# Counts laid node by node within a half, instead of block by block, in PSUM and in the one-hot columns of a graph network kernel

## The diff under test

The PSUM window of a half, before 13 (or 12) blocks of 38 nodes, becomes 38 nodes of 13 (or 12) blocks: the element of node w and block b moves from b*38+w to w*13+b (w*12+b in the aft half). A count product's 11 nodes by 13 blocks are then one run of 143 elements, where they were 13 runs of 11. The one-hot columns are numbered to match, half by half. ScalarE's copy reads PSUM with a step of 13 (12) elements in its inner loop and writes `A` as before. The relation counts, 19 columns in one run before, are written with a step of 12 elements. The register's offset is in nodes, so it counts 13 or 12 elements instead of one. VectorE's preparation gets three more operations for each of its two parts: whether the block is in the aft half, a correction, and its subtraction.

```diff
@@ -39,7 +39,8 @@
 
 TYPE_W = 19
 TYPE_COL = (0, 5, 12, 19)
-REL_C = (BLOCKS - 1 - HALVES[1].start) * GROUP_W
+FORE, AFT = (half.stop - half.start for half in HALVES)
+REL_BLOCK = AFT - 1
 
 LAST_BASE = N - 13
 WIDTH = LAST_BASE + GROUP_W
@@ -253,8 +254,8 @@
 
         whole = A[:].rearrange("p b w -> p (b w)")
         lists = whole.bitcast(I32).rearrange("p (b w) -> p b w", b=BLOCKS)
-        src_i, dst_i, type_i, block_i, first_i, start_i, offset_i = (
-            lists[:, block, WIDTH // 2 - TILES:WIDTH // 2] for block in range(7))
+        src_i, dst_i, type_i, block_i, first_i, start_i, offset_i, aft_i = (
+            lists[:, block, WIDTH // 2 - TILES:WIDTH // 2] for block in range(8))
 
         later = hot[:, 0:2].rearrange("p s h c t -> p (s h c t)").bitcast(F32)
         weights_later = later[:, 0:4 * D].rearrange("p (k d) -> p k d", d=D)
@@ -347,10 +348,10 @@
         def window(group, half):
             count = HALVES[half].stop - HALVES[half].start
             return ps[:, 2 * (group % RING) + half, 0:count * GROUP_W].rearrange(
-                "p (b w) -> p b w", w=GROUP_W)
+                "p (w b) -> p w b", b=count)
 
         def relations(group):
-            return ps[:, 2 * (group % RING) + 1, REL_C:REL_C + GROUP_W]
+            return window(group, 1)[:, :, REL_BLOCK]
 
         def projected(c):
             count = CHUNK if c < CHUNKS - 1 else P
@@ -954,7 +955,8 @@
                     if group:
                         act.wait_ge(copied[half], group)
                     nc.scalar.copy(A[:, HALVES[half], bass.ds(bases[group % 8], GROUP_W)],
-                                   window(group, half)).then_inc(copied[half], 1)
+                                   window(group, half).rearrange("p w b -> p b w")
+                                   ).then_inc(copied[half], 1)
                 for c in range(1, CHUNKS):
                     if PROJECTED[c] == group:
                         high_bits(c)
@@ -1004,8 +1006,7 @@
                     :, tile % GROUP // PAIR, at:at + width, tile % PAIR]
 
             def blocks_of(tile, half):
-                return row(tile, M_AT, TILE_C).rearrange("p (b w) -> p b w", w=TILE_W)[
-                    :, HALVES[half], :]
+                return row(tile, M_AT + (0, FORE * TILE_W)[half], (FORE, AFT)[half] * TILE_W)
 
             def count(group, places):
                 at = [slice(0, TILE_W)] + [bass.ds(value, TILE_W) for value in places]
@@ -1014,7 +1015,7 @@
 
                 def blocks(half, t):
                     return nc.tensor.matmul(
-                        window(group, half)[:, :, at[t]], row(tiles[t], LOW_AT, P),
+                        window(group, half)[:, at[t], :], row(tiles[t], LOW_AT, P),
                         blocks_of(tiles[t], half), start=group == half == t == 0,
                         stop=t == GROUP - 1, skip_group_check=True)
 
@@ -1031,8 +1032,8 @@
                     if group:
                         pe.wait_ge(copied[half], group)
                     nc.tensor.matmul(
-                        window(then, half)[:, :, 0:1], row(tiles[-1], LOW_AT, P),
-                        next_hot[:, group // NEXT % 2, HALVES[half], group % NEXT].unsqueeze(2),
+                        window(then, half)[:, 0, :], row(tiles[-1], LOW_AT, P),
+                        next_hot[:, group // NEXT % 2, HALVES[half], group % NEXT],
                         start=True, stop=False, skip_group_check=True)
 
                 pe.wait_ge(v_hot, hot_made(group))
@@ -1285,10 +1286,10 @@
             def ready_made(part):
 
                 return {name: 1 + STEPS * part + k + 1 for k, name in enumerate(
-                    ("start", "from_base", "next_node", "block", "offset", "row", "placed",
-                     "next_block", "second_row"))}
-
-            STEPS = 9
+                    ("start", "from_base", "next_node", "block", "aft", "offset", "row", "placed",
+                     "lead", "next_block", "second_row", "moved"))}
+
+            STEPS = 12
 
 
             def find_base(part, span):
@@ -1322,6 +1323,11 @@
                 nc.vector.tensor_scalar(by_tile(block_i)[:, span], by_tile(src_i)[:, span],
                                         P.bit_length() - 1, None, ALU.arith_shift_right
                                         ).then_inc(prep, 1)
+
+            def find_aft(part, span):
+                dve.wait_ge(prep, ready_made(part)["block"])
+                nc.vector.tensor_scalar(by_tile(aft_i)[:, span], by_tile(block_i)[:, span],
+                                        HALVES[1].start, None, ALU.is_ge).then_inc(prep, 1)
 
             def find_offset(part, span):
                 dve.wait_ge(prep, ready_made(part)["from_base"])
@@ -1339,9 +1345,24 @@
             def find_placed(part, span):
                 dve.wait_ge(prep, ready_made(part)["offset"])
                 nc.vector.scalar_tensor_tensor(by_tile(edge[:, PLACED, :])[:, span],
-                                               by_tile(block_i)[:, span], float(TILE_W),
-                                               by_tile(offset_i)[:, span], ALU.mult, ALU.add
+                                               by_tile(offset_i)[:, span], float(FORE),
+                                               by_tile(block_i)[:, span], ALU.mult, ALU.add
                                                ).then_inc(prep, 1)
+
+            def find_lead(part, span):
+
+                nc.vector.scalar_tensor_tensor(by_tile(aft_i)[:, span],
+                                               by_tile(offset_i)[:, span],
+                                               -float(FORE * (TILE_W - 1)),
+                                               by_tile(aft_i)[:, span], ALU.add, ALU.mult
+                                               ).then_inc(prep, 1)
+
+            def find_moved(part, span):
+                dve.wait_ge(prep, ready_made(part)["lead"])
+                nc.vector.tensor_tensor(by_tile(edge[:, PLACED, :])[:, span],
+                                        by_tile(edge[:, PLACED, :])[:, span],
+                                        by_tile(aft_i)[:, span], ALU.subtract
+                                        ).then_inc(prep, 1)
 
             def find_next_block(part, span):
 
@@ -1369,18 +1390,21 @@
             find_place(0, first_span)
             find_next_node(0, first_span)
             find_block(0, first_span)
+            find_aft(0, first_span)
             find_offset(0, first_span)
             find_row(0, first_span)
             find_placed(0, first_span)
+            find_lead(0, first_span)
             find_next_block(0, first_span)
             find_second_row(0, first_span)
+            find_moved(0, first_span)
             dve.wait_ge(type_step, 2)
-            dve.wait_ge(prep, ready_made(0)["second_row"])
+            dve.wait_ge(prep, ready_made(0)["moved"])
             dve.wait_ge(constants, 6)
 
             def one_hots(group, count):
                 if group == FIRST:
-                    dve.wait_ge(prep, ready_made(1)["second_row"])
+                    dve.wait_ge(prep, ready_made(1)["moved"])
                     dve.wait_ge(type_step, 4)
                 slot, made = hot_slot(group), count * PAIRS
                 rows = hot[:, slot:slot + count].rearrange("p s h c t -> p (s h) c t")
@@ -1689,15 +1713,18 @@
                     find_next_node(1, other_span)
                 elif group == 11:
                     find_block(1, other_span)
+                    find_aft(1, other_span)
                 elif group == 12:
                     find_offset(1, other_span)
                 elif group == 13:
                     find_row(1, other_span)
                 elif group == 14:
                     find_placed(1, other_span)
+                    find_lead(1, other_span)
                     find_next_block(1, other_span)
                 elif group == 15:
                     find_second_row(1, other_span)
+                    find_moved(1, other_span)
                 if group in LOWS:
                     low_bits(LOWS[group])
                 if group == 4:
```

## The program it belongs to

```python
edge_index = jnp.stack([src, dst])
# first layer: relation-aware mean of messages
rel_vec = rel_emb[rel_ids]
msg = (node_states[src] + rel_vec) @ W_msg.T + b_msg
agg = jax.ops.segment_sum(msg, dst, num_segments=n_nodes)
agg = agg / jnp.maximum(deg, 1.0)[:, None]
# node_states @ W_self.T + b_self + agg, then layernorm(x + ...)
...
# second layer: twice this, with h * sigmoid(h) between
agg = segment_mean(x[src], dst, num_nodes)
agg @ W_l.T + b + x @ W_r.T
# then layernorm(x + ...)
```

## Baseline

| | |
|---|---|
| median of 3 runs | 329.79 us (328.31 to 329.84) |
| profiled execution | 328.83 us, span 327.1 us |
| TensorE (PE) busy | 317.3 us (97%), 3878 products |
| VectorE (DVE) busy | 225.7 us (69%) |
| ScalarE (ACT) busy | 167.1 us (51%) |
| granted TensorE clock, mean of the span | 0.999 of full speed |
| 40 to 160 us of the span | PE 39.5 to 40.0, ACT 32.0 to 33.4, DVE 35.8 to 36.9 of each 40 us |

### Profiler output for the unedited kernel

One profiled execution on the slowest core, in us unless ns is written; L12 is line 12 of the kernel. 1 busy time (PEld: TensorE's weight loads), 2 busy tenths in 40 slices (PEclk: granted clock), 3 DMA queues, 4 the chain that ended last, 5 costly groups with the idle time before them and its releaser, 6 DMA issues.

```text
span 327.1 us, 10217 instructions
## 1 busy us (share of the span) xinstructions
PE 317.3 (97%) x3878; PEld 244.9 (75%) x3878; DVE 225.7 (69%) x531; ACT 167.1 (51%) x370; POOL 5.0 (2%) x20
## 2 busy tenths in 40 slices
PE   4999999999999999999999999999999999999994
PEld 2999999999999999999974554554564545545663
DVE  7999979989989989988687954404408246145154
ACT  2888767789688798797722331321322311211212
POOL 6000000000000000000000000000000000000000
PEclk9999999999999999999999999999999999999999
DMA  6300000000000000000021111111011112220111
GB/s 217 114 4 2 2 4 10 2 4 10 4 3 9 3 5 8 3 7 6 6 64 26 24 27 28 24 27 24 8 22 28 26 24 58 52 57 26 34 45 37
DMA packets 22086, 8.87 MB, mean 27 GB/s; under 512 B 16671, under 2 KB 21652, under 8 KB 22036
## 3 DMA queue, kind: packets, MB, share of 16 engines
q1 hardware_dynamic: 21748, 8.10, 10.2%
q10 hardware_dynamic: 288, 0.07, 0.1%
HBM read 3.02 MB, written 1.60 MB: 14 GB/s over the span
## 4 chain that ended last, share of the span: by engine, by line
PE 94%; ACT 2%; issue 1%; DVE 1%; POOL 1%; ACTq 0%; DVEq 0%; POOLq 0%
PE ps L1118 40%; PE ps L1096 20%; PE ps L1016 19%; PE ps L1191 4%; PE ps L1172 4%; PE ps L1068 2%; PE ps L1148 2%; PE ps L1023 1%; PE ps L1033 1%; ACT counts L956 1%; POOL iota L819 1%; PE ps L1203 1%; PE ps L1053 0%; ACT scaled L899 0%; DVE stats L1524 0%
## 5 line engine op out<-in xcount | busy, mean ns | idle before, releaser
L1118 PE MATMUL ps<-counts,table 128*128 128x512 f16 (+3 forms) x785 | 134.0, 329 | 0.0
L956 ACT CAST counts<-ps 128x494 f32 x208 | 107.0, 576 | 26.2 <-PE ps L1016 25.0
L1118 PEld LDWEIGHTS ps<-counts,table 128*128 128x128 f16 x785 | 63.9, 97 | 65.1 <-issue 0.4
L1016 PE MATMUL ps<-hot 128*128 128x143 f16 (+1 forms) x832 | 88.8, 231 | 0.4 <-issue 0.4
L1096 PE MATMUL ps<-table,counts 128*128 128x128 f16 x1200 | 81.9, 219 | 0.0
L1016 PEld LDWEIGHTS ps<-hot 128*128 128x128 f16 x832 | 71.2, 100 | 1.5 <-issue 0.5
L1096 PEld LDWEIGHTS ps<-table,counts 128*128 128x128 f16 x1200 | 67.8, 97 | 0.0
L1413 DVE TENSOR_TENSOR hot<-iota,edges 128x2200 f16<-128x2200 f16 (+1 forms) x53 | 67.7, 1278 | 0.0
L1023 PE MATMUL ps<-window_hot,hot 128*128 128x19 f16 x416 | 57.6, 178 | 0.0
L1406 DVE TENSOR_TENSOR hot<-iota,edge_rows 128x1536 f16<-128x1536 f16 (+1 forms) x53 | 49.8, 939 | 1.9 <-PE ps L1053 1.8
L1023 PEld LDWEIGHTS ps<-window_hot,hot 128*128 128x128 f16 x416 | 40.9, 99 | 0.2
(11 more groups left out here) (130 smaller groups left out, 214.9 us busy)
## 6 DMA issues: line engine op xcount, KB each, us to landing
edge_rows<-table SPq DMA_TRANSPOSE x54, 2.3
table<-x_turned SPq DMA_DIRECT2D x1, 832.0 KB, 6.6
out<-new_first SPq DMA_DIRECT2D x3, 256.0 KB, 2.5
table<-x_turned SPq DMA_DIRECT2D x1, 512.0 KB, 4.7
out<-hot SPq DMA_DIRECT2D x2, 256.0 KB
window_hot<-table SPq DMA_TRANSPOSE x23, 2.3
iota<-table SPq DMA_TRANSPOSE x21, 2.4
counts<-counts SPq DMA_DIRECT2D x6, 53.0 KB
```

The source lines that it names most:

```text
L956: nc.scalar.copy(A[:, HALVES[half], bass.ds(bases[group % 8], GROUP_W)], window(group, half)).then_inc(copied[half], 1)
L1016: return nc.tensor.matmul(window(group, half)[:, :, at[t]], row(tiles[t], LOW_AT, P), blocks_of(tiles[t], half), start=group == half == t ...
L1118: last = nc.tensor.matmul(ps[:, sums_bank(q), 0:nodes], table[:, b, which, :], A[:, b, at:at + nodes], start=b == which == 0, stop=b + 1 = ...
```

## A guess before measuring

The prediction took TensorE to bound the counting stage, with ScalarE and VectorE waiting for it. It set 1.3 us saved by the products against 1.0 us paid for VectorE's operations and forecast 329.4 us, between 325.8 and 333.5.

## Timing with the edit

The changed kernel takes 330.40 us (median of 20 runs, 329.17 to 330.80); the kernel before took 328.83 us in 20 runs beside it (328.31 to 330.31). The medians lie further apart, 1.57 us, because each kernel's runs fall into two clusters 1.1 to 1.2 us apart, of which the lower holds 13 of 20 runs before and 9 of 20 after; like cluster against like cluster, the change costs 0.7 to 0.8 us.

A forecast was written before the change was run, and what follows sets the result against it.

The forecast's parts named there:

- The cost before group 16: VectorE's three added operations before group 16: about 1.0 us, 0.3 of it slack, so up to 0.6 us more.
- The cost at the start: Three small VectorE operations before the first one-hot, about 0.4 us, for which TensorE's first group waits.
- The gain of the products: TensorE's 832 count products: dense writes give back about 3 ns each, at most 2.5 us; half counted, 1.3 us.
- an even guess in the prediction: Short write runs, or else strided one-hots or register offsets, slow the count products; so half of 2.5 us was counted.
- The copy: ScalarE's 208 stepped copies of 576 ns: 10% longer would cost nearly nothing, with 26 us of waiting for TensorE.
- The strongest way to the other side: TensorE's queue: six register steps a group, 30 ns each, 19 us unhidden; a fifth taken, 333 us; over 0.5% slower: 0.31.

## Looking back

### Why the prediction was wrong

The main cause of the result, 0.3% slower, is the three operations that VectorE got in each preparation, not anything in the new layout. With the three operations alone added to the kernel before it was 0.56% slower (ratio 1.0056, 1.0036 to 1.0077); with the new layout and without them, that is with the correction for the aft half left out and the counts of those blocks wrong, it was 0.55% faster (ratio 0.9945, 0.9925 to 0.9965). I had forecast a kernel faster by 0.3 to 0.4 us, from a saving of 1.3 us against costs of 1.0 us. From the end of group 0 to that of group 102 the traces show the operations to cost 1.61 us (151.89 us with them, 150.28 without) and the layout to save 0.75 us (151.03 before). So by the traces two terms of the sum were mis-sized, the cost too low and the saving too high, and either error alone would have turned the sign.

**The cost before group 16 was the first step that failed.** VectorE prepares the edge lists of group 16 and later while it also makes the one-hots that TensorE is waiting for next. I took 1.0 us of added work in this second preparation, less 0.3 us of slack, for 0.6 us. From the landing of the first edge list to the end of group 16's one-hots VectorE took 30.32 us before (4.62 to 34.94) and 31.98 us after (4.05 to 36.03): 1.66 us more, of which 0.44 us are the first preparation (1.75 us became 2.19) and 1.2 us the second. VectorE has no idle time in this stretch, so what it loses at the start is still lost at group 16 and adds to the rest; 1.66 us less 0.3 us of slack is nearly what group 16 grew by. TensorE waited 0.94 us for VectorE, and group 16 took 3.00 instead of 1.67 us, 1.3 us and not 0.6. With the same layout and no added operations it took 1.66 us, and with the operations added to the old layout 2.73 us.

**The cost at the start was counted in the wrong place.** I let TensorE's first group wait 0.4 us for the first preparation. In the profiles of the changed kernel with and without the operations the first list lands at 4.05 and 4.03 us, and group 0 ends at 9.03 and 9.02: nothing is lost there, since TensorE still has the projection's products under way. The delay turned up later, as 0.28 us between group 0 and group 15 (25.00 against 24.72), and in the stall of group 16. Together the operations cost 1.61 us from group 0 to group 102, and 1.73 us when they were added to the old layout; I had 1.0.

**The gain of the products was right in kind and too large in the sum.** I had put all of it at 3 ns for each count product and counted half. Of 86 groups after the stall, 63 are shorter, by 0.03 us each as a rule, 1.92 us in all; over the 8 count products of a group that is some 4 ns each, more than I had halved. From start to start, two neighbouring products of 132 columns take a median of 62 instead of 65 ns, and one of 143 columns with the relation product behind it 93 instead of 97. The reading behind my 3 ns was rough: of the three products in the row that gave 65 ns, two have 132 columns and not 143. But 22 groups are longer, by 1.26 us in all, so that 0.66 us is left, half of the 1.3 I predicted. The kernel without the added operations has nearly the same groups longer, so the operations are not the reason. Of the longer groups 17 are even-numbered, and TensorE loads its offset registers ahead of each even-numbered group. Each of the 624 register steps that place a product takes a median of 55 ns instead of 46, as offsets are now multiplied by 13 or 12; whether that makes these groups longer was not tried.

That the write is what the layout improves was an even guess in the prediction. It is supported by the kernel that had the new PSUM layout under old one-hot columns: its products write with a step of 13 or 12 elements, two neighbouring ones take 114 ns from start to start instead of 65, and the kernel took 365.5 us. The Trainium skill, PSUM — Partial Sum Buffer, Specifications (TRN2), gives cachelines of 8 bytes and says that a non-contiguous access pattern slows matmuls significantly. By that, an estimate: a run of 11 FP32 values touches six lines, so a product of 13 runs touches 78, a dense one 72 and a stepped one 143. The traces agree with the count: the 6 lines between 78 and 72 go with some 4 ns, the 65 lines between 78 and 143 with some 49 ns, about 0.7 ns a line both times. They don't agree that every non-contiguous pattern is slow: 13 runs of 11 cost those 4 ns and no more. That the lines are the reason is an inference; shown is that the order of the write alone changes the pace.

**The copy was put at nothing, rightly.** ScalarE's copy with a step of 13 or 12 elements in its reading takes 577 ns, 576 before, and has 27 us of waiting beside it.

**The strongest way to the other side did not happen as told.** I feared six new register steps a group in TensorE's queue, and 333 us. There were 624 of them already, six a group, and the change adds none; it makes each 9 ns longer. If they are what lengthens the 22 groups, this took 1.3 us of the saving and not the 4 us that I feared.

This leaves a difference of size open. By the ratio of the runs, the layout without the operations was 1.8 us faster (1.2 to 2.5), which is more than the saving I predicted, and the groups in the trace account for 0.75 us. The eleven runs of the kernel before that stood beside it spread over 1.9 us, and against the three fastest of them the gain is 0.8 us, as in the trace; what spreads them was not tried. The cost of the operations was put too low on either reading.

### What to carry to other kernels

A helper engine that is busy without a pause up to a deadline has no slack of its own: here every operation added ahead of the deadline arrived there in full, 1.66 us, and the distance between the helper's last output and the consumer's first use, 0.3 us, was all there was. Add up the added work from the start of the busy stretch, not from the last preparation. Moving the work eight groups later moved the stall with it: VectorE may make one-hots only four groups ahead, so it waited for TensorE before the moved burst and had no lead when the burst came.

When a layout in PSUM is changed, change the order in which products are written with it: here the new layout with the old order cost 11%, and with the matching order it was worth 0.2% by the trace and 0.55% by the runs.

### What the runs showed that I had not expected

- The order of a product's write to PSUM was worth far more than its number of runs. From start to start, two neighbouring products of 132 columns take 62 ns when they write one run, 65 ns with 12 runs of 11, and 114 ns when no two neighbours are written one after the other.
- ScalarE's read of PSUM didn't mind the step of 13 or 12: 576 and 577 ns for up to 494 elements.
- 19 columns written with a step of 12 elements cost TensorE no time that shows: from the start of a relation product to that of the count product behind it, it is a median of 26 to 28 ns, and was 30 to 32 ns when they were one run.
- The register step that places a product shows its arithmetic. Rows of the source view, first the kernel before, then the changed one (min/median/max in ns):

```profile
L1016 PEldq FUSED_REGOPS  x624: 37/46/51, 8.0 to 161.1; - x156
```

```profile
L1017 PEldq FUSED_REGOPS  x624: 46/55/60, 7.9 to 161.5; - x156
```
